# Self-attention loop: the late rounding between two banks of exponentials, other work behind the scores

**Profile.** The page is one execution under the profiler, slowest core; times in us unless marked ns, Lnnn a source line. Parts: engine busy times, 40 slices in busy tenths (PEclk is TensorE's granted clock), DMA queues, the critical chain, the costliest instruction groups (busy, mean ns, idle before and its releaser), DMA issues. The chain is left out here.

```text
span 1655.8 us, 60095 instructions; the slowest of 8 cores (1652.2 to 1655.8 us)
## 1 busy us (share of the span) xinstructions
PE 1459.0 (88%) x23220; PEld 1152.3 (70%) x23220; DVE 1081.6 (65%) x2632; ACT 1105.9 (67%) x5218; POOL 933.7 (56%) x1399
## 2 busy tenths in 40 slices
PE   5789999999999999999999999997396796997693
PEld 4567777777777777777777777775264484887472
DVE  4567778778777777777777777776353342335455
ACT  3778888888888888888888888885163352333362
POOL 1456777767777677776777777777232132332030
PEclk8999999999999999999999999999698676798796
DMA  6000000000000000000000000000303500000000
GB/s 178 4 6 8 9 11 6 9 9 9 11 6 11 6 9 11 6 11 6 9 11 7 11 7 9 8 7 4 89 1 108 164 1 0 1 1 1 1 1 7
DMA packets 31818, 32.07 MB, mean 19 GB/s; under 512 B 6512, under 2 KB 26928, under 8 KB 31024
## 3 DMA queue, kind: packets, MB, share of 16 engines
q1 hardware_dynamic: 31536, 28.23, 6.3%
HBM read 23.76 MB, written 0.26 MB: 15 GB/s over the span
## 5 line engine op out<-in xcount | busy, mean ns | idle before, releaser
L528 ACT ACTIVATE room<-a_s,a_shift 128x129 f32<-128x129 f32 (+1 forms) x2048 | 666.2, 360 | 24.1 <-DVE a_shift L632 24.0
L485 POOL TENSOR_TENSOR room<-room,a_rden 128x516 f32<-128x516 f32 (+1 forms) x512 | 416.8, 835 | 318.6 <-DVE a_rden L638 318.6
L528 ACT ACTIVATION_READ_ACCUMULATOR room<-a_s,a_shift 128x1 f32 x2048 | 462.1, 226 | 0.0
L631 DVE TENSOR_REDUCE a_shift<-a_s 128x4 f32<-128x516 f32 x256 | 178.0, 696 | 194.8 <-PE a_s L828 179.5
L543 ACT ACTIVATE room<-a_pt 128x512 f32<-128x512 f32 (+1 forms) x257 | 153.1, 596 | 187.6 <-PE a_pt L861 186.2
L828 PE MATMUL a_s<-a_kT,a_qT 64*64 64x128 f32 (+1 forms) x8192 | 225.6, 248 | 0.0
L495 POOL TENSOR_TENSOR a_oT_l<-room,a_oT_h 128x256 fp32r<-128x256 f32 x256 | 187.3, 732 | 20.5
L828 PEld LDWEIGHTS a_s<-a_kT,a_qT 64*64 64x64 f32 x8192 | 197.0, 135 | 0.0
L759 PE MATMUL a_work<-a_xT_h,a_wq_h 128*128 128x256 f32 x508 | 170.2, 335 | 9.9 <-DVE a_qT L605 8.5
L605 DVE TENSOR_TENSOR a_qT<-a_work,a_bq 128x512 f32<-128x512 f32 x254 | 172.7, 680 | 8.3 <-PE a_work L759 1.8
L873 PE MATMUL a_po<-room,a_v 128*64 128x256 f32 x1024 | 167.0, 404 | 6.8 <-DVE a_kT L605 3.6
(11 more groups left out here) (449 smaller groups left out, 3151.3 us busy)
## 6 DMA issues: line engine op xcount, KB each, us to landing
a_early_v<-a_v SPq DMA_DIRECT2D x64, 64.0 KB, 2.0
a_x<-x SPq DMA_DIRECT2D x16, 128.0 KB, 2.4
w_f_w<-L_ffn_w1T SPq DMA_DIRECT2D x1, 2048.0 KB, 11.2
w_f_w<-L_ffn_w3T SPq DMA_DIRECT2D x1, 2048.0 KB, 16.1
w_g_keys<-L_attn_keys SPq DMA_DIRECT2D x1, 2048.0 KB, 11.0
nx_all<-L_attn_WqT SPq DMA_DIRECT2D x1, 1536.0 KB, 13.0
room<-L_xattn_a_li_w SPq DMA_DIRECT2D x5, 256.0 KB, 6.5
nx_all<-L_attn_WqT SPq DMA_DIRECT2D x2, 256.0 KB, 6.4
```

The source lines that it names most:

```text
L485: ins = pool.tensor_tensor(tiles, tiles, rden[:, u % 2, seg:seg + 4].rearrange("p (h a) -> p h a", a=1).broadcast_to([128, 4, width]), ALU ...
L528: ins = act.activation(probs[:, u % P_RING, to:to + width], s[:, first:first + width], ACT.Exp, bias=shift[:, par, seg:seg + 1], accum_out ...
L631: dve.tensor_reduce(by_slot(0), score_tiles(u, LATE_SINK, L_W), X_AXIS, ALU.max, negate=True).then_inc(shift_ready, 1)
```

**Timings so far.**

| what | value |
|---|---|
| time, median of 3 (lowest to highest) | 1657.45 us (1656.95 to 1658.04) |
| the profiled execution: its own time, its span | 1657.55 us, 1655.8 us |
| busy in the span: PE, DVE, ACT, POOL | 88%, 65%, 67%, 56% |
| from 60 to 1080 us, busy us of 1020: PE, DVE, ACT, POOL | 983.50, 789.04, 836.44, 737.12 |
| TensorE's granted clock from 60 to 1080 us | 1.00 |
| late maxima (L631), early maxima (L632): one | 0.696 us, about 0.42 us |
| queries' copy (L605): one | 0.680 us |
| late rounding (L536), late rest (L649): one | about 0.38 us, 0.425 us |
| from 300 to 900 us, DVE L631 waited for PE's scores | 102.1 us, 123 times |
| from 300 to 900 us, ACT L543 waited for PE's transposes | 105.0 us, 140 times |

**Reference program.**

```python
H = 64; HK = 8; HD = 64; DM = 128; WINDOW = 128
q = (x @ Wq.T + bq).reshape(B, S, H, HD).transpose(0, 2, 1, 3)
k = (x @ Wk.T + bk).reshape(B, S, HK, HD).transpose(0, 2, 1, 3)
v = (x @ Wv.T + bv).reshape(B, S, HK, HD).transpose(0, 2, 1, 3)
k = jnp.repeat(k, G, axis=1)
v = jnp.repeat(v, G, axis=1)
scores = jnp.einsum('bhqd,bhkd->bhqk', q, k) * scale
scores = jnp.where(allowed[None, None], scores, neg)      # causal
sink = jnp.broadcast_to(sinks[None, :, None, None], (B, H, S, 1))
probs = jax.nn.softmax(jnp.concatenate([scores, sink], axis=-1), axis=-1)[..., :-1]
o = jnp.einsum('bhqk,bhkd->bhqd', probs, v)
o = o.transpose(0, 2, 1, 3).reshape(B, S, H * HD)
return o @ Wo.T + bo
```

**Change tried.** On ScalarE the late rounding of unit u - 3 moves from ahead of the exponentials of unit u to between those of its two banks. On TensorE the other work of a step moves from ahead of the step's scores to behind them. On VectorE the copy of the other work moves from ahead of the maxima to between the late and the early ones.

```diff
@@ ScalarE
                 for u in range(N + V_LAG + 1):
                     if any(pt_parts(u)):
                         pt_copy(u)
+                    if u < N:
+                        exps(u, 0)
                     if 0 <= u - V_LAG < N:
                         late_round(u - V_LAG)
                     if u < N:
-                        exps(u, 0)
                         exps(u, 1)
@@ VectorE
-                def shifts(u):
-                    par = u % 2
+                by_slot = lambda u, first: shift[:, u % 2, first:first + 4].rearrange("p (k g) -> p k g", k=2)
+
+                def late_shifts(u):
                     dve.wait_ge(scores_done, 4 * (u + 1))
                     need(dve, ex_ready, 2 * (u - 1))
-                    by_slot = lambda first: shift[:, par, first:first + 4].rearrange("p (k g) -> p k g", k=2)
-                    dve.tensor_reduce(by_slot(0), score_tiles(u, LATE_SINK, L_W), X_AXIS, ALU.max, negate=True).then_inc(shift_ready, 1)
-                    dve.tensor_reduce(by_slot(4), score_tiles(u, EARLY_SINK, E_W), X_AXIS, ALU.max, negate=True).then_inc(shift_ready, 1)
+                    dve.tensor_reduce(by_slot(u, 0), score_tiles(u, LATE_SINK, L_W), X_AXIS, ALU.max, negate=True).then_inc(shift_ready, 1)
+
+                def early_shifts(u):
+                    dve.tensor_reduce(by_slot(u, 4), score_tiles(u, EARLY_SINK, E_W), X_AXIS, ALU.max, negate=True).then_inc(shift_ready, 1)
...
+                    if u < N:
+                        late_shifts(u)
                     if other_work(u):
                         other_copy(other_work(u))
                     if u < N:
-                        shifts(u)
+                        early_shifts(u)
@@ TensorE
                     what = other_work(u)
+                    if u < N:
+                        score(u)
                     if what:
                         need(pe, late_ready, min(u - V_LAG, N))
                         {"x": transpose_x, "k": project_k, "v": project_v, "y": transpose_y, "own": take_own}[what[0]](*what[1:])
-                    if u < N:
-                        score(u)
```

**Predicted.** A loop through ScalarE, TensorE and VectorE bounds plain steps; per 16-step block eight steps lose 3.6 us and eight win 1.7, about 1.9 net, 30 us in 16 blocks: 1686 us, 8 times in 10 between 1646 and 1708.

**Effect.** Change in run time: +4.4%.

The changed kernel took 1730.5 us (1727.47 to 1732.53, 4 runs) against 1657.2 us (4 runs): 1.044 times the time before, 95% interval 1.0426 to 1.0454, or 73 us slower. All of it is in the self-attention loop. The last late rounding started 1148.3 us after the start in the kernel before (core 6) and 1223.6 us in the changed one (core 4), 75.3 us later, and an inner block of 16 steps took 73.6 us in place of 68.6. TensorE's granted clock was 1.00 there in both, the higher of its two levels (2.4 GHz), so the clock has no part in it.

What follows compares the result with a forecast made beforehand.

Steps and rivals of the forecast that it cites:

- VectorE's loop: Self-attention steps: first bank through next maxima in series, about 3.7 us, plus 0.67 statistics, 0.9 scaling, 0.6 other work's copy.
- The saving of 0.28 us in plain steps: Plain self-attention steps: moving the rounding out from ahead of ScalarE's exponentials saves 0.28 us, giving 3.85 us a step.
- Other work behind the scores saves almost nothing: TensorE in self-attention: other work moves in front of the transposes, whose copy ScalarE awaits just as long; almost nothing saved.
- The strongest way to a faster kernel: VectorE's 1.3 us idle swallows the later rest; nine plain steps a block keep 0.28 us, about 1617 us; faster: chance 0.22.

**Why the prediction was right in direction and too small.**

**The main cause.** The rounding between the two banks starts 1.3 us after the first exponential, where it had stood 0.3 us ahead of it. VectorE's late rest waits for the rounding, and VectorE takes its instructions in program order; so the rest, the normalisation stage, the queries' copy, the next late and early maxima all stand in a row behind it, and the next exponentials at the end of the row. In a scaling step of the changed kernel that row was 5.36 us long, read from starts, where the kernel before took 4.6. With the late rest moved behind the stage, and nothing else altered, the changed kernel's loss shrank from 4.4% to 0.8% (1655.75 us beside 1645.76 of the kernel before), 4.1 of 5.0 us a block of 16 steps: 2.4 in steps with a stage alone, 0.9 in plain steps, 0.8 in those with a stage and other work. The page *PSUM — Partial Sum Buffer* of the Trainium skill, section "Engine vs sequencer instructions", says that the queues of ScalarE and VectorE are strict first-in, first-out; the trace agrees, as VectorE sat idle 1.15 us in front of the late rest while a scaling that needed nothing of it stood behind.

**VectorE's loop: right for a stage alone, in part by luck where other work follows.** The forecast was a row of 3.7 us on VectorE, longer by 0.67 or 0.9 for a stage and by 0.6 for a copy of other work. Steps with a stage were to take 4.4 and 4.6 us and took 4.35 and 4.63 to 4.64, and all of them fell to 3.9 when the stage left the row. Those with a stage and other work were to take 5.0 to 5.2 and took 5.01, 5.01, 4.96 and 5.36. With the stage out of the row one of the 5.01 and the 5.36 fell by 0.4 us, but the other two stayed at 5.01 and 4.96: there TensorE's order alone makes the step that long, which the forecast had left out, and that both came to the same number was luck. The 5.36 lies above the forecast because the pair of scalings took 1.07 us from start to start, 0.9 in the forecast.

**The saving of 0.28 us in plain steps: right in mechanism, mostly not collected.** The claim was that a step with neither a stage nor other work would take 3.85 us, as ScalarE no longer has the rounding ahead of its exponentials. With the rounding moved alone such steps do take 3.9, and TensorE, which had waited about 0.16 us in them, is idle nowhere: it, and no longer ScalarE, sets the 3.9. But in the changed kernel all five of a block follow a step with other work, and four of them took 4.04 to 4.31. There TensorE's late product had to wait for VectorE's copy of the other work, which now follows the late maxima, and the product with the projections behind it takes 2.2 us before the next scores. Five such steps took 20.85 us a block in place of 19.25 forecast: the sum was too low by 1.6 us. Of these 0.9 came back when the late rest moved behind the stage, so the copy was late for a good part because VectorE's row was.

**"Other work behind the scores saves almost nothing": this step failed.** It was put at nothing, because the other work goes in front of the transposes that ScalarE awaits "just as long". ScalarE awaits them longer. In the kernel before, the key projection took 0.8 us of TensorE ahead of the scores, began while ScalarE was still at the first bank, and made the step only about 0.47 us longer than a plain one (4.60 and 4.13); ScalarE waited 1.08 us for the transposes. Behind the scores its whole length delays them: with only the other work moved, ScalarE waited 1.75 us, such steps took 5.3 us and the kernel 1720.76 us, 1.045 times before. In the changed kernel the three steps a block with other work and no stage took 14.48 us, 13.19 before, and some 12.9 in my forecast (its block of 70.5 us less the other three groups): 1.6 us more that the sum lacked. This term and that of the plain steps, 3.2 us a block, make up the difference between the 1.9 us a block I forecast and the 5.0 measured.

**The two parts do not add.** The rounding moved alone gives 1.051, the other work alone 1.045, both 1.044. The rounding moved alone has a second cost that I had not seen: TensorE's other work, still ahead of the scores, must wait until the late rest has read their common bank, and steps with keys or values take 5.4 us. Moving the other work behind the scores hides that wait, and brings its own delay in its place; with the rounding already late the two orders differ by only 0.7 us a block (74.35 and 73.63). So other work has a price in both orders, and the forecast had none. The next exponentials start at the latest of several arrivals, and in these steps each part alone already makes one of them that late.

**The strongest way to a faster kernel** was that VectorE's idle time of about 1.3 us would swallow the later rest. It did swallow it where no stage stands behind: in a step with a key projection and no stage the late maxima still waited 0.4 us for the scores. It does not where 0.7 to 1.1 us of stage follow. Even with that row broken, the kernel stayed 0.8% above before: by the block sums steps without other work gained 1.9 us a block and steps with it lost 2.8.

**What stays open.** For the four steps with both a stage and other work, the runs do not say how the 2.3 us that they lost are to be shared, as each part alone costs them 3.2; taking the stage out of VectorE's row gave back 0.8. The copy's place between the maxima was not tried apart from the other work's place on TensorE. And the last 0.8% is no longer a wait of TensorE: with the late rest behind the stage it was busy 594.66 us of the 600 from 300 to 900 us, 584.79 in the kernel before, with the same instructions a block. Why they take it longer in the new order was not looked for.

**What to carry to other kernels.**

When an instruction is moved later on one engine to shorten that engine's wait, follow its result to the engine that reads it, and add up everything that stands behind the reader in that queue until the loop closes: idle time there is used up by the delay first, and only what is left over hides work. The same work on TensorE can be cheap in one place and dear in another, here 0.47 us a step ahead of the scores and 1.2 behind them; ask at each place which engine waits for what comes next. If two parts of a change meet at the same wait, price each alone and both together, because their costs are not summed but the latest wins.

**What the runs showed of the hardware.**

The same kernel took 1657.2 us (1654.79 to 1658.04) in the runs beside the changed kernel and 1645.76 and 1644.89 us in the two sets of experiments, 0.7% apart: as large as the last loss that was left here, so that only times of one set were compared.

The pair of scaling instructions (L150, two of 128x128), from the start of the first to the end of the second, took 0.95 us in the kernel before, and 1.15 us in the changed kernel; in the kernel with the rest behind the stage it took 1.31 us. Its length is thus not fixed by its shape; what stretches it was not looked for. In the last of these it lay beside the first bank's exponentials and cost nothing; in the changed kernel it stood in VectorE's row.
